# Eleven and three warming steps in front of the first transposes of a Mamba-2 and ternary FFN block

**Profile.** One profiled execution on the slowest core, in us unless ns is written; L12 is line 12 of the kernel. 1 busy time (PEld: TensorE's weight loads), 2 busy tenths in 40 slices (PEclk: granted clock), 3 DMA queues, 4 the chain that ended last, 5 costly groups with the idle time before them and its releaser, 6 DMA issues.

```text
span 147.8 us, 2987 instructions; the slowest of 8 cores (145.5 to 147.8 us)
## 1 busy us (share of the span) xinstructions
PE 128.1 (87%) x949; PEld 103.5 (70%) x949; DVE 117.4 (79%) x256; ACT 106.2 (72%) x201; POOL 97.5 (66%) x129
## 2 busy tenths in 40 slices
PE   7459999577979999999998989999999999998830
PEld 5238875364857765776874767799799998887820
DVE  0385796899947989999989999999998699464952
ACT  3048699996999899999977467673929947937500
POOL 7327699694197489499969966897875947605010
PEclk9955999987999999999999999999999999999995
DMA  3999920000000000000000000000000100200202
GB/s 97 213 274 340 320 118 0 0 7 2 0 0 2 0 4 0 0 0 4 0 0 0 7 2 4 0 0 0 4 0 0 51 25 2 71 0 2 75 1 71
DMA packets 3411, 6.27 MB, mean 42 GB/s; under 512 B 578, under 2 KB 2628, under 8 KB 3140
## 3 DMA queue, kind: packets, MB, share of 16 engines
q1 hardware_dynamic: 3252, 6.04, 13.4%
q10 hardware_dynamic: 144, 0.04, 0.2%
HBM read 5.03 MB, written 1.05 MB: 41 GB/s over the span
## 4 chain that ended last, share of the span: by engine, by line
PE 45%; issue 16%; ACT 14%; DVE 13%; POOL 4%; DMA 3%; DVEq 1%; POOLq 1%; ACTq 0%
PE pT L1228 6%; PE pZ L1403 6%; PE pC L1425 5%; PE pC L1454 5%; PE pZ L1300 5%; PE pY L1377 4%; DMA X<-x 3%; ACT L1024 3%; PE pC L1265 3%; DVE acc L755 3%; PE pE L1334 3%; ACT sz L1090 2%; PE pG L1365 2%; DVE ve L721 2%; PE pE L1386 2%
## 5 line engine op out<-in xcount | busy, mean ns | idle before, releaser
L1207 ACT ACTIVATE w_f<-pC,colp 128x256 f32<-128x256 f32 x32 | 13.2, 473 | 8.7 <-PE pC L1425 8.0
L755 DVE SCALAR_TENSOR_TENSOR acc<-pC,colp,acc 128x510 f32<-128x510 f32 (+2 forms) x24 | 16.5, 738 | 0.9 <-ACT xbc L1079 0.5
L1425 PE MATMUL pC<-wz_hi,w_t 128*128 128x256 f32 x64 | 16.4, 294 | 0.3 <-ACT w_f L1207 0.2
L1425 PE MATMUL pC<-wz_lo,w_t 128*128 128x256 f32 x64 | 15.7, 282 | 0.0
L1454 PE MATMUL pC<-w_t,uTh 128*128 128x256 f32 x56 | 14.3, 292 | 0.3 <-DVE uTl L971 0.3
L1454 PE MATMUL pC<-w_t,uTl 128*128 128x256 f32 x56 | 13.5, 278 | 0.0
L1425 PEld LDWEIGHTS pC<-wz_hi,w_t 128*128 128x128 f32 x64 | 12.1, 190 | 1.6 <-issue 0.9
L1024 ACT ACT_TABLE_LOAD x10 | 12.8, 1283 | 0.2
L601 POOL TENSOR_TENSOR acc<-acc,xbc 128x511 f32<-128x511 f32 x10 | 12.6, 1282 | 0.0
L544 POOL TENSOR_TENSOR rsf<-vef,mhalf 128x2 f32<-128x2 f32 x4 | 3.0, 751 | 14.5 <-DVE vef L721 14.5
L1265 PE MATMUL pC<-uTh,wx_hi 128*128 128x512 f32 (+1 forms) x28 | 10.8, 392 | 1.9 <-DVE acc L755 1.8
(11 more groups left out here) (196 smaller groups left out, 435.8 us busy)
## 6 DMA issues: line engine op xcount, KB each, us to landing
w_f<-w SPq DMA_DIRECT2D x2, 1024.0 KB, 13.6
X<-x SPq DMA_DIRECT2D x4, 256.0 KB, 6.8
out<-acc SPq DMA_DIRECT2D x8, 128.0 KB, 1.8
wx_f<-w_x SPq DMA_DIRECT2D x2, 384.0 KB, 6.9
wz_f<-w_z SPq DMA_DIRECT2D x1, 512.0 KB, 8.7
wout_f<-w_out SPq DMA_DIRECT2D x1, 512.0 KB, 13.1
colp<-cols ACTq DMA_DIRECT2D x1, 38.5 KB, 4.4
b2f<-b SPq DMA_DIRECT2D x2, 1.0 KB
```

The costliest lines, as they stand in the source:

```text
L755: nc.vector.scalar_tensor_tensor(acc[q % RING][:, tap:L], conv_bank(q)[:, 0:L - tap], colp[:, w:w + 1], acc[q % RING][:, tap:L], ALU.mult, ...
L1207: nc.scalar.activation(hf[q % 2][:, c, :], pF[q % 2][:, c * HALF:(c + 1) * HALF], ACT.Gelu, bias=colp[:, m:m + 1]).then_inc(gelu_ready, 1)
L1425: last = nc.tensor.matmul(pF[q % 2][:, c2 * HALF:(c2 + 1) * HALF], w1_t[:, c, m * P:(m + 1) * P], part[n % 2][:, c, :], start=(c, k) == (0 ...
```

**Old kernel.**

| quantity | value |
|---|---|
| median of 3 runs | 149.23 us (149.15 to 149.67) |
| profiled execution, its own time | 149.64 us |
| span of the slowest core in it (core 4) | 147.8 us, the cores 145.5 to 147.8 us |
| PE busy (core 4) | 128.1 us, 87% |
| VectorE, ScalarE, GpSimd busy | 117.4, 106.2, 97.5 us |
| mean granted TensorE clock, cores 0 to 7 | 0.972, 0.971, 0.954, 0.973, 0.954, 0.962, 0.992, 0.976 |
| chain that ended last, by engine | PE 45%, issue 16%, ACT 14%, DVE 13%, POOL 4%, DMA 3% |

**Reference program.**

```python
def reference(x, in_proj_w, conv_w, ...):
    x = x + _layernorm(_L0_attn_ref(_layernorm(x), in_proj_w, conv_w, ...))
    x = x + _layernorm(_L0_ffn_ref(_layernorm(x), W1, b1, W2, b2))
    return x

# inside _L0_attn_ref
    zxbcdt = x @ in_proj_w.T
    z, xBC, dt = ...                                  # 512, 768 and 8 columns
    xBC = silu(causal_conv(xBC, conv_w) + conv_b)      # 4 taps
    ...                                               # scan over 512 steps, 8 heads of 64, state 128
    y = y * silu(z)
    y = y * rsqrt(mean(y * y) + 1e-05) * norm_w
    return x_in + y @ out_proj_w.T
```

**Change tried.** The number of warming steps goes from 6 to 14. Before, five stood in front of the first transposes ("uT" 0) and one between these and the second ("uT" 1); now eleven stand in front of the first and three between. A warming step itself and the order of all other steps are the same; the wait of VectorE for all warming steps, in front of its second softplus step, goes by the new number.

```diff
-WARMS = 6
+WARMS = 14
...
 ORDER = [
-    ("add tap1", 11), ("warm", 0), ("ln1", 0), ("x state", 7), ("uT hi", 0), ("store", 1), ("warm", 1), ("tap1", 10),
-    ("u", 0), ("a log", 0), ("x state", 3), ("ln1", 1), ("ln1 pow", 0), ("ln1 pow", 1), ("w hi", 0), ("warm", 2),
-    ("warm", 3), ("warm", 4), ("scale state", 7), ("uT hi", 1), ("uT lo", 0), ("u", 1), ("uT lo", 1), ("store", 0),
-    ("w hi", 1), ("w hi", 2), ("w lo", 0), ("w lo", 1), ("uT", 0), ("ln1", 2), ("ln1", 3), ("warm", 5), ("tap0", 0),
-    ("wdt lo", 0), ("u", 2), ("tap1", 11), ("taps", 0), ("uT", 1), ("u", 3), ("uT lo", 2), ("conv in", 0),
...
+    ("add tap1", 11), ("ln1", 0), ("x state", 7), ("uT hi", 0), ("store", 1), ("tap1", 10), ("u", 0), ("a log", 0),
+    ("x state", 3), ("ln1", 1), ("ln1 pow", 0), ("ln1 pow", 1), ("w hi", 0), ("scale state", 7), ("uT hi", 1),
+    ("uT lo", 0), ("u", 1), ("uT lo", 1), ("store", 0), ("w hi", 1), ("w hi", 2), ("w lo", 0), ("w lo", 1),
+    ("warm", 0), ("warm", 1), ("warm", 2), ("warm", 3), ("warm", 4), ("warm", 5), ("warm", 6), ("warm", 7),
+    ("warm", 8), ("warm", 9), ("warm", 10), ("uT", 0), ("ln1", 2), ("ln1", 3), ("tap0", 0), ("wdt lo", 0), ("u", 2),
+    ("tap1", 11), ("taps", 0), ("warm", 11), ("warm", 12), ("warm", 13), ("uT", 1), ("u", 3), ("uT lo", 2),
```

More of the change, by code:

```diff
@@ L31 @@
 SP_STEPS = 15
-WARMS = 6
+WARMS = 14
 ORDER = [
[5 rows of a table removed]
-    ("wdt hi", 0), ("store", 2), ("add inter", 4), ("tap0", 1), ("add inter", 0), ("tap1", 0), ("tap1", 1),
[4 rows of a table removed]
-    ("softplus", 4), ("softplus", 5), ("softplus exp", 0), ("silu", 0), ("silu", 1), ("tap0", 6), ("tap1", 6),
-    ("dt in", 0), ("silu", 2), ("z silu", 0), ("tap1", 7), ("tap0", 7), ("softplus", 6), ("store", 3),
[3 rows of a table added]
+    ("warm", 0), ("warm", 1), ("warm", 2), ("warm", 3), ("warm", 4), ("warm", 5), ("warm", 6), ("warm", 7),
+    ("warm", 8), ("warm", 9), ("warm", 10), ("uT", 0), ("ln1", 2), ("ln1", 3), ("tap0", 0), ("wdt lo", 0), ("u", 2),
+    ("tap1", 11), ("taps", 0), ("warm", 11), ("warm", 12), ("warm", 13), ("uT", 1), ("u", 3), ("uT lo", 2),
+    ("conv in", 0), ("wdt hi", 0), ("store", 2), ("add inter", 4), ("tap0", 1), ("add inter", 0), ("tap1", 0),
[4 rows of a table added]
+    ("conv in", 5), ("softplus", 4), ("softplus", 5), ("softplus exp", 0), ("silu", 0), ("silu", 1), ("tap0", 6),
+    ("tap1", 6), ("dt in", 0), ("silu", 2), ("z silu", 0), ("tap1", 7), ("tap0", 7), ("softplus", 6), ("store", 3),
     ("softplus", 7), ("silu", 3), ("softplus", 8), ("z silu", 1), ("sum exps", 0), ("log dt", 0), ("store", 5),
```

**Effect.** The kernel now needs 5.1% more time.

The changed kernel took 156.94 us (156.75 to 157.25, 4 runs), the kernel before beside it 149.37 us (149.15 to 149.67, 4 runs): ratio 1.0507, 95% interval 1.048 to 1.0534. The page of the changed kernel, slowest core (core 4): span, busy times, the rows of TensorE and its clock in 40 slices, and the chain by engine.

What follows compares the result with a forecast made beforehand. Up to 15 us TensorE waits for input, and ScalarE, GpSimd and VectorE set the pace. Transposes gain 0.43 us, early products 0.2, a later dip stays in: 149.23 - 0.6 = 148.6 us, range 147.4 to 149.9.

Steps and rivals of the forecast that it cites:

- the sum: Late core: first transposes gain 0.43 us, early convolution products count 0.2; together -0.6 us, from 149.23 to 148.6 us.
- two levels of the clock: Warming steps on TensorE: about 0.42 us each at the higher clock, 0.84 measured while warming.
- its strongest way to the slow side: Clock rises late on some core, first transposes start 1.5 to 2 us after u is ready, plus dip: 150.2 us.
- the clock would be held through the start: Eleven steps before the first transposes, three behind: first transposes and early convolution products run at the high clock.
- the 0.43 us: First transposes on the slowest core: 0.66 us at full clock instead of 1.09, a gain of 0.43 us.
- the eleven steps from 1.05 us: Before the first transposes: 4.6 us at high clock, 9.2 at low; end 7.5 to 8.5, near u ready at 8.15.
- the early products at full clock would hardly count: Early convolution products some 1.5 us sooner, but the chain runs over ScalarE, GpSimd and VectorE: only 0.2 us counted.
- a later low clock on any one core could decide: A dip like core 7's around 30 to 34 us may hit any core; slowest counts, so kept in the sum.
- the 0.6 us: Total gain forecast on a late core, taken off 149.23 us to give 148.6 us.

**Why the prediction was wrong.**

The prediction was 148.6 us, in a range of 147.4 to 149.9, and the change took 156.94.

**The main cause is a granted clock of 0.81 for the rest of the kernel, and the step that failed is that the sum had no term for it.** The changed kernel ran on all eight cores at 1.00 until about 16 us and at 0.81 from 17 us on, nearly to the end of its 155 us. Products of 512 columns started 0.26 us apart instead of 0.23, those of 256 columns took 304 ns instead of 282, TensorE's busy time rose from 128.1 to 142.0 us, and its share of the chain that ended last from 45% to 72%. The price is shown by the same program run without it on a second chip: its cores took 144.5 to 147.3 us, against 154.1 to 155.2 us with the 0.81, while the kernel before took 149.04 us there and 149.37 us in the first timing, so a difference between chips in general is not the reason. The prediction named two levels of the clock and asked only when it would rise; its strongest way to the slow side (the clock rises late, the transposes start late, 150.2 us) was another mechanism, and the measured loss, 7.6 us, is nearly eight times the 1.0 us of that.

**What triggers the 0.81 is not settled.** It came in four of four executions of the changed kernel in its first timing, while the kernel before, timed beside it, took 149.15 to 149.67 us. It came in none of ten executions of the same program on a second chip, where in the profile all eight cores also held 1.00 from 8 to 20 us, nor in four of a kernel that is identical up to 27 us on a third. So the change is not sufficient for it. Whether it needs a particular chip, or a state that a chip is in for a while, no run tells apart: which chip ran the first timing is not recorded. That the denser start with all cores at full clock tips the balance there is argued only; no run here turned it on or off by an edit. The Trainium skill, page "TensorE: Matmul & The Clock Gate" (section "Seeing it yourself"), calls such a state a limit on peak current, set off by dense matmuls on three cores of a die. The level agrees (0.81), but the rule as told does not decide here: on the second chip all eight cores ran their products at 1.00 and the state never came. Tried on the second chip, zeros in place of ones (all steps, the first eleven, the last three), six steps held until x had landed, only eleven and one steps, only five and three, and later loads of w1 and w2 all ran without it, as the unedited program did there, and so say nothing of the trigger.

**That the clock would be held through the start: right, but the first transposes did not gain the 0.43 us.** The clock was assumed to rise between 4.5 and 6.5 us, with no row behind that, and the eleven steps from 1.05 us were said to end between 7.5 and 8.5 us; they ended at 9.05 on the slowest core of the first profile and at 8.58 on the same core of the second chip. The first transposes started 0.74 us late and took 0.60 instead of 1.09 us, so they were done 0.25 us later and not 0.43 earlier. This term of the sum had the wrong sign there: the length of the row of steps, 8.00 us, puts the rise on this core at about 7.4 us (an estimate from 0.418 us a record at the slow pace and 0.243 at the fast one). On the second chip the same transposes ran from 8.42 to 9.02 us, 0.22 us ahead of the kernel before.

**That the early products at full clock would hardly count: too low.** It was put at 0.2 us. On core 4 TensorE came to the first input product of `dt` at 16.83 instead of 17.71 us, and VectorE began three of its convolution steps at 28.55 instead of 28.91 us although the clock was already at 0.81; without the 0.81 core 4 on the second chip began them at 27.59 us, 1.3 us ahead of the kernel before. The rows are those of the kernel before and of the changed one with and without the 0.81:

```profile
28.91 2.06 DVE L755 SCALAR_TENSOR_TENSOR acc<-pC,colp,acc 128x510 f32<-128x510 f32 x3 [0.50 <-ACT xbc L1079]
28.55 2.06 DVE L756 SCALAR_TENSOR_TENSOR acc<-pC,colp,acc 128x510 f32<-128x510 f32 x3 [0.63 <-ACT xbc L1080]
27.59 2.06 DVE L756 SCALAR_TENSOR_TENSOR acc<-pC,colp,acc 128x510 f32<-128x510 f32 x3 [0.50 <-ACT xbc L1080]
```

**That a later low clock on any one core could decide: right, and on the second chip it left nothing of the 0.6 us.** On the second chip the changed kernel stood at 149.3 us, 1.0011 (0.9972 to 1.0051) of the kernel before. TensorE idles 1.8 us at 27.3 us (core 4), and on some cores the clock then fell to 0.50 for about 3.4 us. Eight of nine executions had a core whose mean clock shows it and took 149.02 to 149.42 us, the ninth 147.44 us. With three more steps of the same kind in that idle stretch no core fell, and the kernel took 147.67 us, 0.9897 (0.9855 to 0.9939) of the kernel before. The forecast kept the fall and still took 0.6 us off. It worked the 0.6 us out on the slowest core of one profiled execution of 149.64 us, span 147.8 us, and took it off the median of 149.23 us. Over the executions on the second chip the median span of the slowest core was 147.2 us before (24 executions) and 147.4 us in the changed kernel (nine), so the cores that set the time gained nothing. The other cores did: the five that did not fall in the profile before took 145.5 to 146.6 us, the four in the profile of the changed kernel 144.5 to 145.6 us. Why a core that falls keeps so little of the gain is open. Also not run are the three added steps in the kernel before, so it is not shown how much of the 1.55 us belongs to them alone.

**What to carry to other kernels.**

Steps that keep TensorE's clock up bring time only if the slowest core gains: hold the clock in one stretch, and look in every core's row for the next idle stretch behind which it falls, or the gain is lost there. A forecast for a dense kernel on all cores should carry a third outcome, the granted clock at 0.81 for the whole rest, worth 5% here; and one timing does not exclude it, nor prove that an edit brings it. When a result rests on a granted clock, run the unedited program again beside the variants before reading anything from them.

**What the runs showed of the hardware.**

**The column of the granted clock does not show a low clock at the start of a program.** Core 6 of the kernel before reads 1.00 from the start, yet its first transposes took 1.09 us and its products of 256 columns came 0.21 us apart until 13.3 us and 0.12 us apart after it:

```profile
12.00:14.00 2.00, 2.00 (x14) 1.00 0.95 302
7.37 1.09 PE L1228 MATMUL pT<-ident,u 128*128 128x128 f32 x4 [1.68 <-DVE u L732]
12.89 0.41 PE L1265 MATMUL pC<-uTh,wx_hi 128*128 128x256 f32 x1
13.76 0.28 PE L1265 MATMUL pC<-uTl,wx_hi 128*128 128x256 f32 x1
```

So the first convolution input products were slow on all eight cores before, also on cores 6 and 7 with their 1.00. Where the column has not changed yet, the durations have to be read instead.

The same program ran with a granted clock of 0.81 from 17 us on in one set of executions and of 1.00 in another. The loss per product is less than the clock says: eight products of 512 columns began within 2.10 us at 0.81 (16.83 to 18.93 us, 0.2625 us each, which is 512 columns at 1.95 GHz) and within 1.83 us at 1.00 (16.65 to 18.48 us, 0.229 each, above the 0.213 that 512 columns make at 2.4 GHz), so 15% and not 23%.

One execution with zeros in all warming steps was far off: 679.43 us. TensorE ran its steps at a third of the pace of the 1.2 GHz level (1.35 us a record against 0.42) from the first record on, while the granted clock still read 1.00 (timeline of core 0):

```profile
1.05 29.78 PE L1470 MATMUL pE<-blank 128*128 128x256 f32 x22 [1.05 <-POOL blank L521]
30.49 2.90 PE L1231 MATMUL pT<-ident,u 128*128 128x128 f32 x4
```

Twenty-two records took 29.78 us there and 8.00 us in the changed kernel. Nine further executions of that kernel took 148.52 to 149.94 us, so the zeros are not shown to be the reason. Here too the column of the granted clock did not show the state; the durations did.
